# State-space loop: chunk distances 4 to 7 of tiles 2 to 6 moved into the tile's own step, beside two units of the shared experts

### What does this kernel compute?

```python
def step(state, inp):                      # state-space block, 16 heads, 64 wide, 16 states
    x_t, dt_t, dec_t, B_t, C_t = inp
    state = state * dec_t[..., None] + (dt_t * x_t)[..., None] * B_t[:, None, None, :]
    y_t = jnp.einsum('bhdn,bn->bhd', state, C_t)
    return (state, y_t)
...
y = y + xh * D_skip[None, None, :, None]
y = y.reshape(b, L, D_INNER) * silu(z)
mu = y.mean(-1, keepdims=True)
var = ((y - mu) ** 2).mean(-1, keepdims=True)
y = (y - mu) * jax.lax.rsqrt(var + LN_EPS) * ln_g + ln_b
return y @ W_out
...
shared = jax.vmap(lambda w1, w3, w2: _swiglu(flat, w1, w3, w2))(sw1, sw3, sw2)
out = out + shared.mean(0)
```

### What was edited?

Tiles 2 to 6 now get distances 0 to 3 in the step before and 4 to 7 in their own step, on VectorE and GpSimd alike (`first_pairs`). In steps 2 to 6 TensorE and ScalarE take units 0 and 1 at the head of the step, before `left_at_chunk_end`; unit 1 stood between the projections and `states_transposed` before. The places of the 32 units change with it: steps 3 to 5 have places 0 to 4, step 6 has 0, 1, 2, 3 and 5, step 2 has all six. From step 2 on, the transposes of the second normalised tile (`ffn_input_transposed`) come after the last part of the input projection and not before it. The hunks left out reorder ScalarE's `step` as TensorE's.

```diff
--- before.py
+++ after.py
@@ -753,8 +753,9 @@
 
 def filler():
 
-    places = {t: range(1, 6) for t in (2, 3, 5, 6)}
-    places[4] = places[7] = range(6)
+    places = {t: (0, 1, 2, 3, 4) for t in (3, 4, 5)}
+    places[2] = places[7] = range(6)
+    places[6] = (0, 1, 2, 3, 5)
     table = {}
     for t in range(2, NT):
         for place in places[t]:
@@ -784,6 +785,10 @@
     B_ST = (4, 0, 1, 2)
     B_UP, B_DOWN = 5, 6
     FIRST_PAIRS = 5
+
+    def first_pairs(t):
+        return 3 if 2 <= t < NT - 1 else FIRST_PAIRS
+
     unit = filler()
     NK = P // Q
     w_in_b = sb("w_in_b", [P, KD - KA, 2 * C])
@@ -1054,7 +1059,7 @@
             chunk_products(0, 0, range(FIRST_PAIRS))
 
         def last_products(t, q):
-            chunk_products(t, q, range(FIRST_PAIRS, Q))
+            chunk_products(t, q, range(first_pairs(t), Q))
 
         def step(t, q, more, more2):
             if t > 0:
@@ -1066,7 +1071,7 @@
                 b_by_chunk(t + 1)
                 if t + 3 < NT:
                     rsqrt(0, t + 3)
-                chunk_products(t + 1, 1 - q, range(FIRST_PAIRS))
+                chunk_products(t + 1, 1 - q, range(first_pairs(t + 1)))
             rsqrt(1, t)
             rsqrt(2, t)
 
@@ -1313,17 +1318,18 @@
         def step(t, q, more, more2):
             if more2:
                 input_transposed(t + 2)
-            if not more:
+            if t >= 2:
                 shared(t, 0)
+            if 2 <= t < NT - 1:
+                shared(t, 1)
             left_at_chunk_end(t)
-            if more:
-                shared(t, 0)
             chunk_updates(t)
             if more2:
                 pe.wait_ge(s_u, 4 * t + 2)
                 projection_in(t + 2, 0)
                 projection_in(t + 2, 1)
-            shared(t, 1)
+            if not more:
+                shared(t, 1)
             states_transposed(t)
             shared(t, 2)
             from_states(t)
@@ -1351,10 +1357,13 @@
                 projection_in(t + 2, 2)
             if not more:
                 shared_down(2 * UN - 1)
-            ffn_input_transposed(t)
+            if t < 2:
+                ffn_input_transposed(t)
             if more2:
                 pe.wait_ge(s_pos, t + 3)
                 projection_in(t + 2, 3)
+            if t >= 2:
+                ffn_input_transposed(t)
             router(t)
 
             pe.wait_ge(s_lg, t + 1)
...
...
@@ -1774,18 +1787,27 @@
             skip(t, q)
 
         def step(t, q, more, more2):
+            f = first_pairs(t)
+            if 2 <= t < NT - 1:
+                inside_chunks(t, q, [f + 1])
+                shared(t, 0)
+                f += 1
             if 0 < t < NT - 1:
-                inside_chunks(t, q, range(FIRST_PAIRS + 1, Q))
+                inside_chunks(t, q, range(f + 1, Q))
             if t > 0:
                 skip(t, q)
+            if 2 <= t < NT - 1:
+                shared(t, 1)
             offset_added(t)
             if more:
                 softplus(t + 1)
-            shared(t, 0)
+            if not more:
+                shared(t, 0)
             states(t, q)
             if more:
                 running_sums(t + 1, 1 - q)
-            shared(t, 1)
+            if not more:
+                shared(t, 1)
             if more2:
                 convolution(t + 2, q, range(3))
             shared(t, 2)
@@ -1801,24 +1823,25 @@
             if t + 3 < NT:
                 input_normed(t + 3)
             centred(t, q)
+            f = first_pairs(t + 1)
             if more:
                 inside_chunks(t + 1, 1 - q, [2])
             squares_summed(t)
             if more:
-                inside_chunks(t + 1, 1 - q, range(3, FIRST_PAIRS - 1))
+                inside_chunks(t + 1, 1 - q, range(3, f - 1))
             shared(t, 4)
             if more:
-                inside_chunks(t + 1, 1 - q, [FIRST_PAIRS - 1])
+                inside_chunks(t + 1, 1 - q, range(max(3, f - 1), f))
             variance(t)
             if more:
-                inside_chunks(t + 1, 1 - q, [FIRST_PAIRS], ["moved"])
+                inside_chunks(t + 1, 1 - q, [f], ["moved"])
             output(t)
             if more:
-                inside_chunks(t + 1, 1 - q, [FIRST_PAIRS], ["summed"])
+                inside_chunks(t + 1, 1 - q, [f], ["summed"])
             ffn_input(t)
+            shared(t, 5)
             if more and not more2:
                 inside_chunks(t + 1, 1 - q, range(FIRST_PAIRS + 1, Q))
-            shared(t, 5)
 
         def last():
             shared_added(1)
```

### What does the profiler show before the change?

One profiled execution on the slowest core, in us unless ns is written; L12 is line 12 of the kernel. 1 busy time (PEld: TensorE's weight loads), 2 busy tenths in 40 slices (PEclk: granted clock), 3 DMA queues, 4 the chain that ended last, 5 costly groups with the idle time before them and its releaser, 6 DMA issues. The chain is left out here.

```text
span 1495.0 us, 20871 instructions
## 1 busy us (share of the span) xinstructions
PE 1422.0 (95%) x8112; PEld 1063.7 (71%) x8112; DVE 707.9 (47%) x1470; ACT 385.8 (26%) x812; POOL 266.9 (18%) x379
## 2 busy tenths in 40 slices
PE   8899999998798999999989989999999999999998
PEld 4556665676677878777776768567868878778776
DVE  0245544549988887678767336511112121121124
ACT  1111221265545544444531210001111111111110
POOL 2011111214244151313324002310000000000003
PEclk9999999999697999999999999999999999999999
DMA  9733327400100122221232349655577577686734
GB/s 368 270 143 113 113 113 279 158 1 1 43 8 1 43 71 64 71 65 50 86 121 77 92 176 339 220 205 214 216 269 288 194 291 258 225 290 229 257 124 161
DMA packets 129888, 235.73 MB, mean 158 GB/s; under 512 B 8203, under 2 KB 40971, under 8 KB 125206
## 3 DMA queue, kind: packets, MB, share of 16 engines
q1 hardware_dynamic: 121846, 214.21, 40.0%
q0 software_dynamic: 4864, 15.21, 2.9%
q10 hardware_dynamic: 3104, 5.31, 1.0%
HBM read 217.34 MB, written 18.94 MB: 158 GB/s over the span
## 5 line engine op out<-in xcount | busy, mean ns | idle before, releaser
L2346 PEld LDWEIGHTS psC<-C_hTs,C_w 128*128 128x128 f32 x1536 | 209.3, 190 | 6.7 <-issue 6.7
L2346 PE MATMUL psC<-C_hTs,C_w 128*128 128x160 f32 x1536 | 212.1, 300 | 0.0
L2552 DVE TENSOR_TENSOR C_hTs<-C_sl,psC 128x160 f32<-128x160 f32 x128 | 41.1, 321 | 209.8 <-ACT C_sl L2422 209.8
L2354 PE MATMUL psC<-C_w,C_hTs 128*128 128x512 f32 x256 | 114.1, 598 | 0.9 <-DVE C_hTs L2552 0.8
L1100 PE MATMUL psAB<-arena,w_in_a 128*128 128x128 f32 x768 | 109.1, 279 | 1.4 <-ACT arena L1473 1.2
L2422 ACT ACTIVATE C_sl<-psC 128x160 f32<-128x160 f32 x128 | 38.9, 304 | 266.0 <-PE psC L2346 193.9
L2275 POOL DMA_INDIRECT C_gathered<-expert_rows,C_slot_i x16 | 16.7, 1046 | 478.6 <-DMA expert_rows<-C_gathered 474.0
L1100 PEld LDWEIGHTS psAB<-arena,w_in_a 128*128 128x128 f32 x768 | 97.7, 194 | 4.8 <-ACT arena L1473 2.2
L341 PEld LDWEIGHTS psAB<-arena 128*128 128x128 f32 x768 | 88.1, 192 | 14.0 <-issue 7.1
L341 PE MATMUL psAB<-arena 128*128 128x128 f32 x768 | 92.6, 278 | 2.1 <-ACT arena L522 1.4
L2354 PEld LDWEIGHTS psC<-C_w,C_hTs 128*128 128x128 f32 x256 | 47.3, 190 | 55.6 <-issue 54.6
(11 more groups left out here) (283 smaller groups left out, 2351.7 us busy)
## 6 DMA issues: line engine op xcount, KB each, us to landing
C_w<-in_ew SPq DMA_DIRECT2D x48, 1024.0 KB, 9.4
C_w<-in_ew SPq DMA_DIRECT2D x16, 2048.0 KB, 10.8
arena<-in_sw SPq DMA_DIRECT2D x96, 256.0 KB, 3.4
arena<-in_ctxT SPq DMA_DIRECT2D x16, 1024.0 KB, 7.0
arena<-in_ctx SPq DMA_DIRECT2D x16, 1024.0 KB, 7.0
w_in_a<-in_ew SPq DMA_DIRECT2D x16, 1024.0 KB, 7.2
C_w<-in_sw SPq DMA_DIRECT2D x8, 1024.0 KB, 15.8
C_w<-in_sw SPq DMA_DIRECT2D x3, 2048.0 KB, 13.2
```

Of the source, the lines that this page charges most:

```text
L2346: mm = nc.tensor.matmul(ps[:, 2 + m % 3, a * CAP:(a + 1) * CAP], w_of(q, a, k, m), xsT[q][:, k, :], start=(k == 0), stop=(k == KD - 1))
L2354: mm = nc.tensor.matmul(ps[:, 5 + q, :], eT[q][:, m, 0:P], w2[q][:, m, :], start=(m == 0), stop=(m == MH - 1))
L2552: nc.vector.tensor_tensor(eT[q][:, m, :], sl[m % 2][:, 0:CAP], ps[:, 2 + m % 3, CAP:2 * CAP], ALU.mult).then_inc(s_e, 1)
```

### What were the times without the change?

| | |
|---|---|
| time, median of 3 (lowest to highest) | 1494.71 us (1494.54 to 1495.18) |
| the profiled execution: its time, its span | 1496.75 us, 1495.0 us |
| PE busy over the span | 1422.0 us, 95% |
| DVE / ACT / POOL busy over the span | 707.9 / 385.8 / 266.9 us |
| state-space loop, stretch 430 to 790 us: PE busy, mean of 30 us | 26.26 to 29.66 us |
| the same stretch: DVE busy, mean of 30 us | 18.46 to 27.55 us |
| granted TensorE clock: 430 to 490, 610 to 640, 790 to 820 us | 0.83, 0.94, 0.92 |
| granted clock in the rest of 490 to 790 us | 1.00 |

### What was predicted before the run?

TensorE was taken to bound the loop, so new waits lengthen the run. Costs of 24 us less wins of 6 gave about plus 18, taken as plus 16: predicted 1511 us, range 1501 to 1519 us.

### What happened to the run time?

New time over old: 1.0237, so slower.

The changed kernel takes 1531.13 us (median of four, 1525.98 to 1534.03) where the kernel before takes 1494.95 us beside it: 1.0237 times as long, 95% interval 1.0208 to 1.0266, or some 36 us more. The profiled execution is the fastest of the four, with a span of 1524.3 us against 1495.0 us.

A forecast was written before the change was run, and what follows sets the result against it.

The forecast's parts named there:

- TensorE bounds the loop: Whole loop: TensorE is busy about 28 of every 30 us, so every new wait goes straight into the end.
- The copy of the transposed input is covered: Steps 2 to 5: the two units cover ScalarE's copy of the transposed input, 0.8 us a step, minus 3 us.
- Units back to back: Units 0 and 1: the second needs the first's gated result, about 0.9 us a step with hand-offs, plus 4.5 us.
- The router right behind its transposes: Router: it waits for ScalarE's 0.58 us copy, about 0.9 us in four steps, plus 3.5 us.
- States 2 us late in steps 2 to 5: State transposes: VectorE is held before unit 0's multiply and TensorE arrives 2 us too early, plus 8 us.
- Step 6, the step of the prediction that failed: Step 6: about 9 us of wait behind the chunk updates, and 2 us for centring at empty place 4; plus 8 us.
- The clock, the second failure: Step 1 and head of step 4: lighter VectorE tail and perhaps no clock dip, minus 3 us, an estimate.
- Shaving the sum of 18 us to 16: Total: about plus 18 us taken as plus 16, since VectorE may be less late than counted.

### Why the direction was right and the size was not

Main cause: in steps 2 to 6 the change put two units of the shared experts at the head of the step, with VectorE's distances 5 to 7 of the tile behind the first unit's multiply, and took the second unit away from the place before TensorE's state transposes. VectorE came late with the states and TensorE stood waiting. Its waits for the states grew from 2.8 to 18.6 us. With the three distances moved ahead of the multiply and no other edit the kernel took 1515.76 us in place of 1531.13 us, and these waits were 9.0 us; with the second unit put back as well, 1505.51 us and 6.0 us. With some 1494.6 us before, these two orders are about 25 of the 36 us. They hang together: the second unit put back alone made the kernel slower, 1544.82 us, since TensorE then waited 6.14 us a step for GpSimd at the chunk end instead.

Not all of the 25 us is lateness of the states. When the second unit went back on top of VectorE's order, the profiles show the waits for the states 3.0 us shorter (9.0 to 6.0), those for a unit's multiply 3.7 us (4.9 to 1.2) and the one for the residual 2.3 us, while waits for the second normalised tile grew by 2.6 us (0.5 to 3.1). So most of what that edit won is that two units no longer stand back to back.

The queues are the reason: the first unit's multiply stands ahead of distance 5 on VectorE, so VectorE idled 6.49 us beside work that was ready (with the order turned, it had done all three distances before the multiply could start). By the Trainium skill, PSUM — Partial Sum Buffer, section "Engine vs sequencer instructions", the queues of VectorE, ScalarE and GpSimd are strictly first in, first out; this trace agrees with its 6.49 us.

Point by point:

- TensorE bounds the loop, and new waits go into the end: right. 25.8 us more of waits and 3.5 us more of busy time are the 29.3 us of the span.
- The copy of the transposed input is covered, 3 us won: right, 3.8 us of waiting became 0.8.
- Units back to back cost 0.9 us a step, since the second needs the first one's gated result: right, 1.00 us where it shows alone. In step 5 it was 2.42 us: there the VectorE instructions that add the finished shared output to the residual stand between, which the forecast had not seen.
- The router right behind its transposes waits 0.9 us in four steps: right, 0.73 us, 2.9 us in all. With the transposes put back ahead of the projection the kernel took 1534.53 us and waited 8.8 us for the normalised tile, so the price bought off a larger wait.
- States 2 us late in steps 2 to 5: right in three steps, 2.27 us, and too much in step 5, 0.52 us.
- Step 6, the step of the prediction that failed, a term sized at about half: no projection stands behind the chunk updates there, and the forecast was plus 8 us, 9 us of wait in place of 1.4 and 1.7, and 2 us for the centring. Measured, the step grew by 16.9 us, taken from the router's start at the ends of steps 5 and 6 in the two traces (814.47 minus 760.63 us before, 847.25 minus 776.54 us after). The 9.90 us fit. The centring cost 4.40 us, more than twice the forecast: the three instructions of distance 1 of tile 7 (1.09, 1.09 and 1.24 us) stand before it on VectorE. And the lower clock behind both waits, for which there was no term, cost 1.7 us at the state transposes and 2.7 us at the output product. With step 6's places put back the kernel took 1520.86 us, about 10 us less.
- The clock, the second failure: the forecast took 3 us off for a lighter VectorE tail in step 1 and for a dip of the clock at the head of step 4, and had no term for new dips. In the profile the 3 us came, but by luck, as the other profiles show. Step 1 ended 1.7 us earlier because its products from the states took 3.79 us, at the full clock, and not 6.47 us. With VectorE's distances moved ahead, and with both orders turned, the tail was as light, but the products took 6.50 and 5.59 us and step 1 ended at 490.25 and 489.41 us, where it had ended at 489.73 us before. The down projection at the head of step 4 took 1.88 us in place of 3.42 us, and 3.49 us again with the distances moved ahead. The missing term is the new dips: the state transposes after the 2.27 us waits of steps 2 and 4 took 3.51 and 3.55 us for 1.9, a down projection in step 5 took 3.62 us after a wait of 2.42 us, and step 6 lost the 1.7 and 2.7 us above. Steps 2 to 5 grew by 17.6 us, where the forecast's terms for them give about 12 us (3.6 for units back to back, 3.5 for the router and 8 for the states, less 3 for the covered copy).
- A win that the forecast did not count: step 7 became 3.9 us shorter. VectorE now multiplies the last unit of step 6 ahead of two distances of tile 7 and not behind them, and a wait of 1.69 us and the slow running of the product behind it (3.75 us, now 1.98 us) went. The profiles of the changed kernel and of all five edits of it have it, 57.4 us in place of 61.3 us.
- The median against the profile: the profiled execution was the fastest, with a mean granted clock of 0.975; the slowest, 1534.03 us, had 0.967. So what of the 36 us in the median lies beyond the profile's 29.3 us is put down to more slow stretches; that is argued, not isolated.
- Shaving the sum of 18 us to 16 because VectorE might be less late than counted: wrong, in three of four steps the count was good to 0.3 us.
- The waits inside the loop, as the two traces have them: 15.8 us of waits for the states, 4.3 us for the output product, 3.0 us at the router, 2.3 us for units' multiplies, 1.9 us for the residual, 2.2 us more before the mean of step 1 (where TensorE had arrived earlier, at a higher clock), 1.8 us of small ones, less 3.0 us at the chunk end and the 1.7 us of the last unit's multiply, 26.6 us in all.

Where the last 10.9 us lie, with both orders turned, is read from the traces alone. That profile is 7.6 us longer than the one before, and against it steps 2 to 5 take 0.3 us more, step 6 takes 11.6 us more (waits of 4.67 and 4.40 us with slow running behind both) and step 7 takes 3.9 us less. So in steps 2 to 5 the moved distances and the router's order, less the covered copy, came out even. What stays open: a kernel with place 4 of step 6 filled and both orders turned was not run, nor one with the distances alone put back in the step before, so what moving them is worth by itself was not measured.

### What carries over to other kernels?

When filler work moves to the front on the bounding engine, look at the small instruction that each piece of filler needs on the other engines: in an in-order queue it holds up everything behind it. Put the work that the end depends on ahead of it, and count anew what stands beside each wait: taking a 5.4 us unit away from a wait that had 1.42 us left over, with VectorE coming later too, made it 9.90 us. In a loop that fills one engine, allow for a slower clock behind each new wait: here it added 1.7 us to a wait of 9.90 us and 2.7 us to one of 4.40 us.

### What did the hardware show that was not expected?

TensorE's clock fell after waits that were short, but not after each of them. After the 9.90 us wait five microseconds ran at a granted 0.52, nearly all at the 1.2 GHz level. After waits of 2.26 and 2.27 us in steps 2, 3 and 4 the same 16 transposes took 3.51, 1.97 and 3.55 us, at a granted 0.53, 1.00 and 0.51:

```profile
513.00 3.51 PE L1229 MATMUL psAB<-ident,arena 128*128 128x128 f32 x16 [2.26 <-DVE arena L1702]
...
589.98 1.97 PE L1229 MATMUL psAB<-ident,arena 128*128 128x128 f32 x16 [2.27 <-DVE arena L1702]
```

With step 6's places put back the three took 3.48, 2.37 and 2.51 us. So the wait alone does not tell. Nor is a long wait needed: in the kernel before, four products in step 4 took 3.42 us where their like take 1.9, at a granted 0.54, after no wait longer than 0.77 us:

```profile
624.42 3.42 PE L1291 MATMUL psAB<-arena 128*128 128x512 f32 x4
```

The Trainium skill, TensorE: Matmul & The Clock Gate, section "What's actually happening", says that the throttled clock is the default state and that activity releases it; the 0.52 after the longest wait agrees.
